# Node tiles of 125 nodes, runs of 128 edges for five nodes, counts side by side in PSUM

## The chip, the core and the metric

The kernel runs on one core of a Trainium2 chip. The metric is the time of one execution on the device in microseconds; the median of three runs of the kernel before is 553.25 us (553.09 to 553.95). Engines are named as in the profile: PE multiplies matrices, PEld loads PE's weights, DVE and ACT work on rows of elements, POOL issues the indirect transfers, SP's queue issues the plain transfers and the transposes.

## What is computed

One graph layer and one expert layer, each added to its input:

```
x = x + gnn(layernorm(x))              # 3125 nodes, 256 features
    deg  = number of edges of each src ; h = x @ W.T
    out[s] = sum over edges (s, d):  deg[s]^-0.5 * deg[d]^-0.5 * h[d]
x = x + moe(layernorm(x))              # 8 experts, the 2 likeliest of each node
```

There are 53,125 edges in the list, sorted by their destination, and one more loop for each node. An edge is a pair of node numbers; nodes have 17 edges in the list on average. The expert layer takes a softmax over 8 logits, picks two experts for each node and runs two 256x256 products with a gelu between them.

## The kernel before

**Node tiles.** The 3125 nodes lie in 25 tiles (`NT`) of 128 lanes: 24 full ones, and a last one with 53 nodes and 75 empty lanes. `X` holds them as 128 lanes x 25 tiles x 256 features.

**Edges.** Each edge becomes one number, `dst * 3200 + src` (L858 to L860, DVE), which goes to a table in memory (SP's queue, L491). A run is a row of 128 successive entries of that table, and belongs to four successive destination nodes (`GROUP = 4`). There are 25 x 32 = 800 runs (`NG`), and each starts where the first edge of its four nodes stands. To find these starts, DVE compares the largest value of each 128-entry chunk with the 800 bounds, in `NH = 7` columns of 128 (L877, L878, one pair of instructions for each column), POOL gathers one chunk for each bound (L617, seven transfers), DVE scans them (L931 to L938), and POOL gathers the 800 runs (L624, seven transfers). PE turns the starts into one row (L1350) and DVE takes the largest difference from it (L943 to L948), which gives the number of rounds: one, if no four nodes have more than 128 edges. The same number is the count of passes of the edge loop below.

**Degrees.** Between these steps DVE writes pairs of one-hot matrices for 16 chunks of sources at a time (L907), 26 times, and PE multiplies them (L1339) into a table of degrees.

**Features.** 25 tiles are normalised, transposed and multiplied by W (L1361, L1371), split in two halves of 16 bits and kept (L750, L992). After it PE transposes the gathered runs (L1427), and DVE splits each edge into the lane of its source and a key: tile of the source and place among the four destinations (L1029 to L1036).

**Edge loop.** For each tile of 128 destinations (t = 0 to 24), 32 runs are counted. For a run DVE writes two one-hot matrices: `hotlow`, 128 edges x 128 source lanes, and `hotkey`, 128 edges x 100 keys (`COLS` = 25 source tiles x 4 nodes), 16 runs at a time (L1047). PE multiplies them (L1403): the result is the number of edges from each source lane to each key. Four runs (`SETW`) share a PSUM bank; they are written interleaved, 4 neighbouring columns of each run for each source tile, so that 25 x 16 counts lie in the order in which ACT copies them to `CNT` (L762). A set of four runs is one copy, 8 copies make a tile. SP's queue then transposes the 128 x 3200 counts (L508) into `AT`; `CNT` has two buffers and four banks. From t = 6 (`SHIFT`) on PE also aggregates, behind every second set (L1385): ten products of 128x128 counts and 128x256 features, five times in a tile, and DVE adds each to `X` (L1056). The five tiles that a step of this works through are aggregated together, and the step waits for their transposes. PE's order is written out: two sets, one aggregate, two sets, one aggregate, and so on.

**Routing.** Five chunks of five tiles. PE transposes the normalised rows (L1443) and computes logits (L1451), DVE picks the two experts in a chain of short instructions (`pick`), computes the row numbers (`place`), and POOL sends each tile's rows to two places (L683, ten transfers a chunk). Empty lanes exist in the last tile alone: in the last chunk `pick` multiplies by `live` (L1134), and `place` adds a large number (L1151), so that their rows fall out of bounds.

**Experts and end.** 56 tiles of rows are loaded, multiplied (L1498, L1510) and returned (L692). SP's queue loads the returned rows in five transfers (L558), DVE adds them to `X` in 50 instructions (L1294, L1296), and five transfers and two small ones store the result (L563 to L566).

## Time and profile before

| | |
|---|---|
| median of three runs | 553.25 us |
| the profiled execution: time, span from first to last instruction | 553.2 us, 551.5 us |
| mean granted clock of PE | 0.825 |
| busy: PE, PEld, DVE, ACT, POOL | 389.5, 327.8, 405.8, 256.6, 173.6 us |
| chain that ended last: PE, DVE, SP's queue, DMA | 49%, 20%, 10%, 6% |

The busy times are sums over stages with different limits; which engine sets the time has to be read from each stage. The chain of waits goes back from the last instruction, at each step to what released it. An instruction's row gives its start, its duration, the engine, the line and in brackets the idle time before it with what ended it. On DVE and ACT the next instruction can start before the one ahead has ended, so that the distance of two starts is somewhat shorter than a duration.

### The profile page before, as it was taken

The numbers are of one execution on the slowest core, as the hardware profiler recorded it, in microseconds if no ns is written. First come the engines' busy times: TensorE is split into PE (matmuls) and PEld (weight loads), VectorE is DVE, ScalarE is ACT, GpSimd is POOL, SyncE is SP. The second block draws the span as 40 slices with busy tenths as digits, with TensorE's granted clock in tenths as the row PEclk, the third lists the DMA queues.
The fourth block names the chain that finished last, engine by engine and source line by source line (L and its number), as shares of the span: only waits on it lengthen the run. The fifth ranks groups of instructions, "written<-read, shape, count | busy, mean of one in ns | idle before, by whom it ended". The sixth has DMA issues, their size and how long they took to land.

```text
span 551.5 us, 12528 instructions
## 1 busy us (share of the span) xinstructions
PE 389.5 (71%) x3866; PEld 327.8 (59%) x3866; DVE 405.8 (74%) x926; ACT 256.6 (47%) x659; POOL 173.6 (31%) x213
## 2 busy tenths in 40 slices
PE   2255899546899999999999676340049999999200
PEld 1153787334699999999988576340047677777100
DVE  3999966699788888888656877769944556555196
ACT  0797069447455555555500133371046667777100
POOL 4136036540000000000000107767707888555300
PEclk9998579866699999999999755555569999999755
DMA  6911000038667665755692202222435777965396
GB/s 213 376 46 31 1 2 0 11 81 179 121 120 121 122 120 121 121 121 121 120 280 86 86 13 88 107 97 87 169 64 124 133 136 153 139 143 112 122 392 214
DMA packets 145864, 67.46 MB, mean 122 GB/s; under 512 B 122683, under 2 KB 138753, under 8 KB 145677
## 3 DMA queue, kind: packets, MB, share of 16 engines
q1 hardware_dynamic: 136012, 52.53, 40.6%
q0 software_dynamic: 5760, 14.14, 8.1%
q10 hardware_dynamic: 4032, 0.03, 0.9%
q8 instruction: 34, 0.56, 0.5%
q14 instruction: 26, 0.20, 0.1%
HBM read 21.18 MB, written 18.76 MB: 72 GB/s over the span
## 4 chain that ended last, share of the span: by engine, by line
PE 49%; DVE 20%; SPq 10%; issue 8%; DMA 6%; ACT 3%; POOL 2%; POOLq 0%; DVEq 0%; ACTq 0%
PE bank L1385 25%; SPq L542 8%; PE bank L1403 5%; PE bank L1371 4%; PE bank L1498 3%; DMA arena<-arena 3%; PE bank L1339 3%; PE bank L1510 3%; PE bank L1443 2%; DVE X L1294 2%; DVE X L1296 2%; DVE second L907 2%; SPq L464 2%; PE bank L1361 1%; POOL dispatched_rows L683 1%
## 5 line engine op out<-in xcount | busy, mean ns | idle before, releaser
L1385 PE MATMUL bank<-arena 128*128 128x256 f16 x1250 | 150.5, 274 | 1.9 <-DMA arena<-arena 1.9
L1385 PEld LDWEIGHTS bank<-arena 128*128 128x128 f16 x1250 | 118.9, 98 | 15.5 <-issue 2.1
L762 ACT ACTIVATE arena<-bank 128x400 f16<-128x400 f32 x200 | 88.1, 508 | 82.8 <-PE bank L1403 77.3
L1498 PE MATMUL bank<-arena 128*128 128x128 f16 x672 | 61.8, 228 | 28.4 <-DMA arena<-dispatched_rows 25.5
L1056 DVE SCALAR_TENSOR_TENSOR X<-bank,rsdown,X 128x256 f32<-128x256 f32 x125 | 58.0, 479 | 31.8 <-PE bank L1385 31.8
L1498 PEld LDWEIGHTS bank<-arena 128*128 x672 | 49.0, 99 | 41.2 <-issue 31.2
L692 POOL DMA_INDIRECT expert_rows<-arena x56 | 57.0, 1018 | 45.3 <-DVE arena L1275 34.5
L1403 PE MATMUL bank<-second,arena 128*128 128x100 f16 x800 | 57.5, 221 | 16.9 <-DVE second L1047 11.8
L1403 PEld LDWEIGHTS bank<-second,arena 128*128 128x128 f16 x800 | 49.3, 105 | 22.4 <-ACT arena L762 11.5
L1266 DVE SCALAR_TENSOR_TENSOR arena<-arena 128x256 f16<-128x256 f32 x56 | 28.7, 514 | 46.1 <-ACT arena L834 43.5
L1047 DVE TENSOR_TENSOR arena<-iotah,second 128x2048 f16<-128x2048 f16 x50 | 60.8, 1215 | 1.5 <-PE bank L1403 1.4
L683 POOL DMA_INDIRECT dispatched_rows<-arena x50 | 49.8, 996 | 37.6 <-DVE arena L1156 21.0
L645 POOL MEMSET done<- 1x1 f32 x1 | 0.1, 89 | 191.1 <-DVE X L1056 191.1
L829 ACT ACTIVATE arena<-bank,arena 128x128 f32<-128x128 f32 x112 | 45.1, 453 | 29.3 <-PE bank L1498 24.6
L1510 PE MATMUL bank<-arena 128*128 x336 | 47.7, 276 | 2.8 <-DVE arena L1266 2.3
L1047 DVE TENSOR_TENSOR second<-keytab,second 128x1600 f16<-128x1600 f16 x50 | 49.2, 984 | 0.0
L1510 PEld LDWEIGHTS bank<-arena 128*128 128x128 f16 x336 | 27.6, 97 | 15.1 <-issue 4.9
L1339 PE MATMUL bank<-second 128*64 128x50 f16 x416 | 25.2, 224 | 10.9 <-DVE second L907 10.2
L1339 PEld LDWEIGHTS bank<-second 128*64 128x64 f16 x416 | 22.6, 149 | 13.8 <-DVE second L907 13.4
L834 ACT ACTIVATE arena<-arena 128x256 f16<-128x256 f32 x56 | 28.4, 508 | 1.8
L907 DVE TENSOR_TENSOR second<-iotah,second 128x1024 f16<-128x1024 f16 (+1 forms) x52 | 28.7, 617 | 0.5 <-PE bank L1339 0.5
L1275 DVE SCALAR_TENSOR_TENSOR arena<-bank,arena 128x256 f32<-128x256 f32 x56 | 26.7, 477 | 2.8 <-issue 2.1
(276 smaller groups left out, 519.8 us busy)
## 6 DMA issues: line engine op xcount, KB each, us to landing
arena<-expert_rows SPq DMA_DIRECT2D x5, 1280.0 KB, 12.3
arena<-in_L_ffn_w SPq DMA_DIRECT2D x16, 256.0 KB, 6.3
second<-in_L_ffn_w SPq DMA_DIRECT2D x16, 256.0 KB, 3.9
X<-in_x SPq DMA_DIRECT2D x4, 768.0 KB
out<-X SPq DMA_DIRECT2D x4, 640.0 KB
dispatched_rows<-arena SPq DMA_DIRECT2D x9, 130.0 KB
arena<-in_L_ffn_b SPq DMA_DIRECT2D x1, 1024.0 KB, 5.7
arena<-dispatched_rows SPq DMA_TRANSPOSE x56
```

Of the source, the lines that this page charges most:

```text
L542: sp.dma_start_transpose(xts[:, u, :, :], xs[bass.ds(row, P), 0:D].bitcast(F16)).then_inc(s_xt[u], 16)
L683: pool.indirect_dma_start(xs, bass.IndirectOffsetOnAxis(posI[:, t, w:w + 1], 0), rows16[:, c % RB, q, :].bitcast(I32), None, bounds_check= ...
L692: pool.indirect_dma_start(ybuf, bass.IndirectOffsetOnAxis(idxI[:, j:j + 1], 0), ysb[:, j % YR, :], None, bounds_check=2 * NP - 1, oob_is_e ...
L762: act.activation(CNT[:, t % 2, :].rearrange("p (a d) -> p a d", a=NT)[:, :, g * SD:(g + 1) * SD], bank[g % CB][:, 0:NT * SD].rearrange("p ...
L829: act.activation(hidf[:, j % 2, f * P:(f + 1) * P], bank[j % HB][:, f * P:(f + 1) * P], ACT.Gelu, bias=b1t[:, f, j:j + 1], scale=tab[:, 0, ...
L1047: last = dve.tensor_tensor(hot[:, s, :, :].rearrange("p w (c b) -> p w c b", b=2), table.rearrange("p (c b) -> p c b", b=2).unsqueeze(1).t ...
L1056: dve.scalar_tensor_tensor(X[:, a, :], half_slot(n), rsdown[:, a:a + 1], X[:, a, :], ALU.mult, ALU.add).then_inc(s_aa, 1)
L1339: last = mm(bank[7][0:DL, 0:DH], srclows[:, b % DR, c, :], srchighs[:, b % DR, c, :], start=False, stop=False)
L1385: last = mm(half_slot(n), AT[:, d % (2 * BT), c * BT + q, :], H[:, s, d, :], start=(j == 0 and s == 0), stop=(j == BT - 1 and s == 1))
L1403: last = mm(bank[g % CB][:, 0:NT * SD].rearrange("p (a d) -> p a d", a=NT)[:, :, w * GROUP:(w + 1) * GROUP], hotlow[:, g // SPS, g % SPS * ...
L1498: last = mm(bank[j % HB][:, f * P:(f + 1) * P], wparts[:, bass.ds(expert[j], 1), 0, sw, k * D + f * P:k * D + (f + 1) * P].rearrange("p e ...
L1510: last = mm(bank[3 + j % 4][:, 0:D], hid[:, j % HB, sh, k * P:(k + 1) * P], wparts[:, bass.ds(expert[j], 1), 1, sw, k * D:(k + 1) * D].rea ...
```

## The change

A tile now holds 125 nodes (`TN`), so that all 25 tiles are alike, and every tile has three empty lanes. A run belongs to five destination nodes (`GROUP = 5`), and there are 25 x 25 = 625 runs in `NH = 5` columns. `hotkey` has 126 columns (`KEYS`, one of them never matches) of which PE reads 125. A tile's 25 runs come in eight sets of 4, 3, 3, 3, 3, 3, 3 and 3 (`SETS`), the first 13 and the other 12 in one DVE step each. A run's 125 counts lie side by side in its bank, and ACT's copy brings them into the order of `CNT`: it reads five neighbouring counts, then jumps to the next run's.

A source's node number must be spread to 128 lanes for each tile. For this DVE has three more instructions ahead of the edge values: the number of the tile by a product and a shift, and the number plus three times the tile. DVE clears lanes 96 to 127 of `X` at the start, in five instructions, and the loads of `x` wait for them; before, POOL cleared one tile. The loads and stores of `X` and the loads of the returned rows are split into lanes 0 to 111 and lanes 112 to 124. `live` and the large number are applied in every chunk, to all five tiles. Two small transfers that cleared returned rows fall away, and POOL clears the three lanes of `CNT`.

```
-    GROUP = 4
-    GPT = P // GROUP
+    TN = N // NT
+    CUT = TN // 16 * 16
+    GROUP = 5
+    GPT = TN // GROUP
...
+    KEYS = COLS + COLS % 2
+    PER125 = 4195
+    SETS = (4, 3, 3, 3, 3, 3, 3, 3)
+    STEP = (sum(SETS[:SPS]), sum(SETS[SPS:]))
...
@@ sync @@
-            sp.wait_ge(s_pad, 3)
+            sp.wait_ge(s_pad, 2)
...
-            for a in range(0, FULL, 6):
-                sp.dma_start(X[:, a:a + 6, :],
-                             x[a * P:(a + 6) * P, :].rearrange("(t p) c -> p t c", p=P)).then_inc(s_x, 16)
...
+            for a in range(0, NT, BT):
+                part = rows_of(x[a * TN:(a + BT) * TN, :])
+                sp.wait_ge(s_lanes, a // BT + 1)
+                sp.dma_start(X[0:CUT, a:a + BT, :], part[0:CUT]).then_inc(s_x, 16)
+                sp.dma_start(X[CUT:TN, a:a + BT, :], part[CUT:TN]).then_inc(s_x, 16)
...
-                sp.dma_start(yplanes[:, c * BT:(c + 1) * BT, :, :], planes[:, c * BT:(c + 1) * BT, :, :]).then_inc(s_planes[c], 16)
+                sp.dma_start(yplanes[0:CUT, at, :, :], planes[0:CUT, at, :, :]).then_inc(s_planes[c], 16)
+                sp.dma_start(yplanes[CUT:TN, at, :, :], planes[CUT:TN, at, :, :]).then_inc(s_planes[c], 16)
...
-            sp.dma_start(out[FULL * P:FULL * P + cut, :], X[0:cut, FULL, :]).then_inc(s_out, 16)
-            sp.dma_start(out[FULL * P + cut:N, :], X[cut:TAIL, FULL, :]).then_inc(s_out, 16)
+                sp.dma_start(part[0:CUT], X[0:CUT, t:t + BT, :]).then_inc(s_out, 16)
+                sp.dma_start(part[CUT:TN], X[CUT:TN, t:t + BT, :]).then_inc(s_out, 16)
@@ gpsimd @@
-            pool.memset(X[:, FULL, :], 0.0).then_inc(s_pad, 1)
+            const(pool.memset(CNT.rearrange("p s (a d) -> p s a d", a=NT)[:, :, :, TN:P], 0.0))
@@ scalar @@
-                    act.activation(CNT[:, t % 2, :].rearrange("p (a d) -> p a d", a=NT)[:, :, g * SD:(g + 1) * SD],
-                                   bank[g % CB][:, 0:NT * SD].rearrange("p (a d) -> p a d", a=NT),
+                    first, sd = GROUP * sum(SETS[:g]), GROUP * SETS[g]
+                    act.activation(CNT[:, t % 2, :].rearrange("p (a d) -> p a d", a=NT)[:, :, first:first + sd].rearrange(
+                                       "p a (w d) -> p a w d", d=GROUP),
+                                   bank[g % CB][:, 0:NT * sd].rearrange("p (w a d) -> p a w d", a=NT, d=GROUP),
                                    ACT.Copy).then_inc(s_cc, 1)
@@ vector @@
+            for a in range(0, NT, BT):
+                dve.memset(X[TN // 32 * 32:P, a:a + BT, :], 0.0).then_inc(s_lanes, 1)
             dve.wait_ge(s_edges, 96)
...
+            link(dve.tensor_scalar(esrc[:], fsrc[:], float(PER125), None, ALU.mult))
+            link(dve.tensor_scalar(esrc[:], esrc[:], 19, None, ALU.arith_shift_right))
+            link(dve.scalar_tensor_tensor(fsrc[:], esrc[:], float(P - TN), fsrc[:], ALU.mult, ALU.add))
...
-                if c == NB - 1:
-                    link(dve.tensor_scalar(picked[:, BT - 1, :], picked[:, BT - 1, :], live[:], None, ALU.mult))
+                link(dve.tensor_scalar(picked[:], picked[:], live[:], None, ALU.mult))
...
-                if c == NB - 1:
-                    link(dve.tensor_scalar(ranks[:, BT - 1, :], ranks[:, BT - 1, :], dead[:], None, ALU.add))
+                link(dve.tensor_scalar(ranks[:], ranks[:], dead[:], None, ALU.add))
@@ tensor @@
-                        for w in range(SETW):
-                            last = mm(bank[g % CB][:, 0:NT * SD].rearrange("p (a d) -> p a d", a=NT)[:, :, w * GROUP:(w + 1) * GROUP],
-                                      hotlow[:, g // SPS, g % SPS * SETW + w, :], hotkey[:, g // SPS, g % SPS * SETW + w, :],
+                        s, first = g // SPS, sum(SETS[g // SPS * SPS:g])
+                        for w in range(SETS[g]):
+                            last = mm(bank[g % CB][:, w * COLS:(w + 1) * COLS],
+                                      hotlow[:, s, first + w, :], hotkey[:, s, first + w, 0:COLS],
```

The first place is DVE's order from the start of the program to the first reduction; `second` is the memory that holds the edges, and 104x512 is their layout. Before:

```order
L858 CAST second<-second 104x512
L859 CAST second<-second 104x512
L860 SCALAR_TENSOR_TENSOR second<-second 104x512
L863 TENSOR_REDUCE chmax<-second 104x4
L865 TENSOR_TENSOR second<-second 104x511
```

And now:

```order
L862 MEMSET X 32x1280 x5
L864 CAST second<-second 104x512
L865 CAST second<-second 104x512
L866 TENSOR_SCALAR second<-second 104x512
L867 TENSOR_SCALAR second<-second 104x512
L868 SCALAR_TENSOR_TENSOR second<-second 104x512
L869 SCALAR_TENSOR_TENSOR second<-second 104x512
L872 TENSOR_REDUCE chmax<-second 104x4
```

Five clears stand ahead of the first cast, and three instructions between the casts and the edge value.

The second place is PE's order in a tile of the edge loop that also aggregates; `bank0` to `bank3` take counts, `bank4` and `bank5` aggregates, the ISA and REGISTER_ALU rows set up waits. Before:

```order
L1403 MATMUL bank0<-second,arena 128x25x4 x4
L1401 REGISTER_ALU
L1403 MATMUL bank1<-second,arena 128x25x4 x4
L1392 ISA x2
L1381 ISA
L1385 MATMUL bank4<-arena 128x256 x10
L1401 REGISTER_ALU
L1403 MATMUL bank2<-second,arena 128x25x4 x4
```

And now:

```order
L1413 MATMUL bank0<-second,arena 128x125 x4
L1410 REGISTER_ALU
L1413 MATMUL bank1<-second,arena 128x125 x3
L1401 ISA x2
L1390 ISA
L1394 MATMUL bank4<-arena 128x256 x10
L1410 REGISTER_ALU
L1413 MATMUL bank2<-second,arena 128x125 x3
```

The order of sets and aggregates is the same; a set has 4 or 3 products of 125 columns in place of 4 of 100.

The third place is DVE's order in the first routing chunk, behind the sum of the two one-hots. Before:

```order
L1131 TENSOR_TENSOR arena<-arena 128x40
L1132 TENSOR_TENSOR arena<-arena 128x40
L1135 CAST arena<-arena 128x40
L1136 TENSOR_TENSOR arena<-arena 128x5
L1137 TENSOR_SCALAR arena<-arena 128x5
```

And now:

```order
L1140 TENSOR_TENSOR arena<-arena 128x40
L1141 TENSOR_TENSOR arena<-arena 128x40
L1142 TENSOR_SCALAR arena<-arena 128x40
L1143 CAST arena<-arena 128x40
L1144 TENSOR_TENSOR arena<-arena 128x5
```

L1142 is the product with `live`, which only the last chunk had; the large number comes back in the same way a few instructions later.

## Rows read from the trace of the kernel before

**Rows 1.** Stretch 163.8 to 274: us, busy PE, PEld, DVE, ACT, POOL, clock, DMA, GB/s.

```profile
163.80:274.00 110.20, 110.20 (x1313) 101.03 (x1311) 97.03 (x142) 57.29 (x129) 0.00 (x0) 1.00 0.64 121
```

**Rows 2.** Timeline of PE in the edge loop: start us, us, line, operation, count.

```profile
159.84 0.52 PE L1403 MATMUL bank<-second,arena 128*128 128x100 f16 x8
160.20 1.25 PE L1385 MATMUL bank<-arena 128*128 128x256 f16 x10
161.29 0.52 PE L1403 MATMUL bank<-second,arena 128*128 128x100 f16 x8
```

**Rows 3.** Chain of waits, transposes, first and last of three: start us, us, what.

```profile
118.97 6.35 DMA arena<-arena
...
137.08 5.72 DMA arena<-arena
```

**Rows 4.** Chain of waits from 14 us, one of seven turns.

```profile
14.29 0.66 DVE second L877
...
14.97 0.60 DVE cg L878
...
15.59 0.66 DVE second L877
```

**Rows 5.** Timeline of POOL, fourth chunk's first transfer; in brackets the wait before it.

```profile
373.61 0.97 POOL L683 DMA_INDIRECT dispatched_rows<-arena  x1 [2.91 <-DVE arena L1109]
```

**Rows 6.** Chain of waits, first microseconds.

```profile
0.82 0.53 POOL second L572
...
1.97 0.33 POOL X L576
```

**Rows 7.** Timeline of DVE, the casts of the edges.

```profile
6.29 0.43 DVE L858 CAST second<-second 104x512 f32<-104x512 int32 x1 [6.29 <-DMA second<-in_src]
...
7.09 0.69 DVE L860 SCALAR_TENSOR_TENSOR second<-second 104x512 f32<-104x512 f32 x1
```

**Rows 8.** Chain of waits from 105 to 109 us.

```profile
105.23 1.06 PE bank L1427 x7
...
107.90 0.59 DVE second L1032
...
108.51 1.00 DVE second L1033
```

**Rows 9.** Timeline of POOL at 12.3 us.

```profile
12.30 0.85 POOL L611 MEMSET arena<- 128x896 f32 x1 [5.97 <-DVE arena L871]
```

**Rows 10.** Waits of ACT, 40 to 80 us: total us, times, longest.

```profile
ACT deg L739 <- PE bank L1356: 19.7, 1, 19.7
```

**Rows 11.** Chain of waits from 30 to 50 us.

```profile
37.97 2.33 DVE arena L931 x7
...
42.79 3.15 PE bank L1350 x14
```

**Rows 12.** Timeline of DVE at 48 us, with the wait before it.

```profile
48.00 1.18 DVE L907 TENSOR_TENSOR second<-iotah,second 128x1024 f16<-128x1024 f16 x2 [0.51 <-PE bank L1339]
```

**Rows 13.** Timeline of DVE in the edge loop, half a tile.

```profile
116.26 1.22 DVE L1047 TENSOR_TENSOR arena<-iotah,second 128x2048 f16<-128x2048 f16 x1
117.40 0.98 DVE L1047 TENSOR_TENSOR second<-keytab,second 128x1600 f16<-128x1600 f16 x1
```

**Rows 14.** Costliest groups, the copy of counts: total busy us, mean ns, idle before.

```profile
L762 ACT ACTIVATE arena<-bank 128x400 f16<-128x400 f32 x200 | 88.1, 508 | 82.8 <-PE bank L1403 77.3 <-DMA arena<-arena 5.5
```

**Rows 15.** Timeline of DVE at 10.3 us.

```profile
10.30 0.89 DVE L869 COPY arena<-bank 1x416 f32<-1x416 f32 x1 [0.49 <-PE bank L1310]
```

**Rows 16.** Timeline of PE in the expert stage.

```profile
504.15 1.07 PE L1498 MATMUL bank<-arena 128*128 128x128 f16 x12
```

**Rows 17.** Timeline of DVE in the last routing chunk.

```profile
378.20 0.23 DVE L1134 TENSOR_SCALAR arena<-arena 128x8 f32<-128x8 f32 x1
378.46 0.18 DVE L1135 CAST arena<-arena 128x40 f16<-128x40 f32 x1
```

**Rows 18.** Timeline of SP's queue, the last store.

```profile
548.43 0.91 SPq L566 DMA_DIRECT2D out<-X  x1
```

More of the change, by code:

```diff
@@ L41, in gnn_moe @@
     COLS = GROUP * NT
-    SETW = 4
-    SPT = GPT // SETW
-    SD = SETW * GROUP
-    STEP = 16
-    STEPS = GPT // STEP
-    SPS = STEP // SETW
+    KEYS = COLS + COLS % 2
+    PER125 = 4195
+    assert all(s * PER125 >> 19 == s // TN for s in range(NP)) and NP * PER125 < 1 << 24
+    SETS = (4, 3, 3, 3, 3, 3, 3, 3)
+    SPT = len(SETS)
+    STEPS = 2
+    SPS = SPT // STEPS
+    STEP = (sum(SETS[:SPS]), sum(SETS[SPS:]))
+    STEPW = max(STEP)
     NS = NT * SPT
@@ L63, in gnn_moe @@
     EPS = 1e-5
-    CONSTS = 14
-    assert NT % BT == 0 and NB % 2 == 1 and EP >= E and KD == 2 and NT * P == NP
+    CONSTS = 16
+    assert NT % BT == 0 and NB % 2 == 1 and EP >= E and KD == 2 and TN * NT == N and GPT * GROUP == TN == 125 and sum(SETS) == GPT
     ctx = ExitStack()
@@ L198, in gnn_moe @@
         hself = late(P, [5, D], F32)
-        hotkey = late(P, [STEPS, STEP, COLS], F16)
+        hotkey = late(P, [STEPS, STEPW, KEYS], F16)
         winI = late(P, [NG], I32)
@@ L295, in gnn_moe @@
         s_x = sem("x_loaded")
+        s_lanes = sem("empty_lanes_cleared")
         s_w = sem("small_weights_loaded")
@@ L522, in _ @@
             sp.dma_start(xs[NE * REG:NE * REG + P, :], zrow[:]).then_inc(s_zero, 16)
-            for a in range(2 * N, 2 * NP, P):
-                n = min(P, 2 * NP - a)
-                sp.dma_start(ybuf[a:a + n, :], zrow[0:n, 0:D].bitcast(F32)).then_inc(s_zero, 16)
             sp.wait_ge(s_tail, 1)
@@ L1293, in _ @@
                     dve.wait_ge(s_xup, t + 1)
-                    link(dve.scalar_tensor_tensor(X[:, t, :], yplanes[:, t, 0, :], cw[:, t, 0:1], X[:, t, :],
-                                                  ALU.mult, ALU.add))
-                    dve.scalar_tensor_tensor(X[:, t, :], yplanes[:, t, 1, :], cw[:, t, 1:2], X[:, t, :],
-                                             ALU.mult, ALU.add).then_inc(s_fin, 1)
+                    for k in range(2):
+                        add = dve.scalar_tensor_tensor(X[0:TN, t, :], yplanes[0:TN, t, k, :], cw[0:TN, t, k:k + 1],
+                                                       X[0:TN, t, :], ALU.mult, ALU.add)
+                        if k == 0:
+                            link(add)
+                    add.then_inc(s_fin, 1)
         @block.tensor
```

38 lines of the change are left out of this document (17 added, 21 removed).

## The prediction

> **What bounds the kernel now.** I read the chain of waits first, then the busy times by stretch, then the timelines of the engines that the chain names. In the edge loop from 163.8 to 274 us PE is busy all the time at a granted clock of 1.00 (its level of 2.4 GHz), DVE 97 of 110 us, ACT 57 [rows 1]: PE is the bound there. Within a tile, eight count products take 0.36 us from their start to that of the next aggregate, and an aggregate of ten products 1.09 us [rows 2]; four and five of them make 1.44 + 5.45 = 6.9 us a tile. Ahead of that stretch the chain runs through three transposes, one behind the other (118.97 to 142.8 us), with ACT's copies between them [rows 3]: nothing that PE saves there moves the end. The first 55 us are a chain of DVE instructions that wait for each other, seven turns of which search the first chunks [rows 4]. In routing, POOL's transfers are the bound inside a chunk, but at the fourth chunk POOL stands idle for 2.91 us until DVE has placed the rows [rows 5], so that what DVE does longer up to there moves the end.
>
> **The sum** goes against the profiled execution, 553.2 us (span 551.5 and 1.7 around it), which is the median of the runs, 553.25, to 0.05.
>
> *1. Start.* The SP queue no longer waits for POOL's clear of one tile (0.33 us and the gap behind it [rows 6]), so the edges land 0.35 us earlier, at 5.94 in place of 6.29 [rows 7]. But DVE first clears five pieces of 1280 elements, and the trace has no such instruction. Two rows with 800 elements bound it: 0.59 us where two elements go through in a cycle, 1.00 where one does [rows 8]. Their difference is 1.03 ns an element at one a cycle, and 0.18 us fixed; spaced 0.08 closer than they last, as DVE's are (1.14 us from start to start of 1.22 in the edge loop, below), five clears take 3.8 us or 7.1. POOL's clear of 896 elements in 0.85 us [rows 9], 0.95 ns an element, is the nearest row and lies by the slow end, which I take. DVE begins at about 0.9 us, as POOL does (0.82), and reaches the first cast at 8.0, which is 1.7 late; at the fast end it would be done before the edges, 0.35 early. The Trainium skill, VectorE: DVE Perf Modes, section Zero memsets can be issued as uint32 (trn2), says that a memset takes one cycle for each element whatever its type; no run here shows it on DVE, and by it the clears are at the slow end too. The three new instructions cost two casts' worth (0.43 + 0.03) and one like L860 (0.69 + 0.03): 1.64 us, up to 2.2 if the conversions go one a cycle. Together +3.3, from +1.3 to +3.9. The loads of `X` now wait for the clears, and they have cover: ACT, their reader, waits 19.7 us for the degrees after it has read them all [rows 10].
>
> *2. Search.* Two of seven turns fall away, 1.30 us each from start to start [rows 4]: -2.6. Two of seven scans go, 2.33 / 7 each: -0.67. PE's row of starts has 10 instructions for 14, 0.9 us less of 3.15 [rows 11], and the wait of 0.51 us that DVE had behind it [rows 12] goes; DVE's next instructions are queued right behind it, so nothing is late in its place. Five other instructions that go one element a cycle shrink: two from 896 to 640, one from 384 to 128, two from 799 to 624, at 1.03 ns: -1.15. Sum -4.9, or -4.4 if the wait stays.
>
> *3. Before the loop.* PE transposes five pieces for seven, 1.06 x 2/7 = -0.3 [rows 8]. DVE's eight instructions on 800 runs now have 625: two at one a cycle -0.36, three at two a cycle -0.27, two that write pairs -0.36. Sum -1.3. 625 is odd: if that took the two-a-cycle rate from the last five, they would cost 0.23 more each (three) and 0.47 (two), and the sum is +1.0. I take the first, since an odd row still splits into two nearly equal halves; this is a guess, with both ends kept.
>
> *4. First tiles.* DVE's one-hots of a tile have 25 x 128 elements for 32 x 128 and 25 x 126 for 32 x 100. At two a cycle (1.22 - 0.98 us for 448 elements more [rows 13], 0.53 ns each) that is -0.48 and -0.03 a tile. Only the first tile of it lies on the chain; later the transposes set the pace, and these are not touched: they move all 128 x 3200 counts as before. ACT copies 3125 counts a tile for 3200 in as many instructions (508 ns for 400 [rows 14]), -0.1 for the chain. Sum -0.6. ACT's reads now jump after every five counts, 75 or 100 times a copy. For nothing: the present copies read in one line but jump 25 times at the writing side, and take 508 ns for 400 counts all the same. Against: DVE's copy of 416 elements from PSUM that writes every fourth place takes 0.89 us [rows 15], where 416 at one a cycle make 0.18 + 0.43 = 0.61, so 0.7 ns a jump. That is up to 70 ns a copy, and 20 copies stand on the chain (four ahead of the first transpose, eight ahead of each of the next two): from 0 to +1.4. I take 0.
>
> *5. Full speed.* 100 columns take 45 ns (0.36 / 8) and 256 take 109 (1.09 / 10) [rows 2]: 0.41 ns a column, so 125 columns take 55. A tile then needs 25 x 55 = 1.38 us of counts in place of 1.45, -0.07. Tiles 7 to 24 run at this speed, 18 of them (110.2 us and 6.9 each give 16 in the stretch of [rows 1], two lie ahead): -1.2. DVE, with 5 aggregate sums and 0.5 us less of one-hots a tile, stays below PE. Bounds: at 52 ns, which is 125 columns at 2.4 GHz and nothing else, -2.7; at the 89 ns that a 128-column product takes in the expert stage (1.07 / 12) [rows 16], 2.2 us a tile and +14. In the same 45 ns the trace loads new weights for every product; I stay with that line.
>
> *6. Routing.* One product with `live` and one addition more in each of four chunks, 0.26 us from start to start for 8 elements [rows 17] and a little more for 40, 0.27: 8 x 0.27 = +2.2. DVE's instructions depend on each other, and POOL's idle time at the fourth chunk [rows 5] hands the delay on whole; behind it POOL has the chunk's other nine transfers queued, one behind the other, and hides nothing. Low end +1.1, if ACT's part covers half.
>
> *7. End.* The loads of returned rows come in ten pieces for five, first pieces smaller; DVE waits for the first, and all bytes together are the same: 0. At the very end one store fewer is issued; the last issue took 0.91 us [rows 18] and its landing partly hid it: -0.3 (0 to -0.9). The two small clears of SP's queue that fall away are not on the chain: 0.
>
> Sum: 3.3 - 4.9 - 1.3 - 0.6 - 1.2 + 2.2 - 0.3 = -2.8, so 550.4 us.
>
> **Rivals.**
> - *The products become bound by their own issue.* Each of the 25 runs loads new weights, and the 128-column products of the expert stage are 89 ns apart [rows 16]. If 125 columns fell there, the full-speed tiles would take 0.78 us more, 18 x 0.78 + 1.2 - 2.8 = +12.4: 565.6, slower. It decides from 64 ns a product, where 2.8 us are used up. Against it: the expert stage takes its weights from addresses in registers, and the 45 ns of [rows 2]. The Trainium skill, TensorE: Matmul & The Clock Gate, section Back-to-back issue gap, puts a stream of weight loads and products of 128 columns at about 81 ns each; the trace's 45 ns at 100 columns do not agree, and by 81 ns the time would be 562.
> - *ACT's scattered reads.* If every element, not every jump, paid 0.7 ns, a copy would cost 0.27 us more, and 20 of them +5.5: 555.9, slower. At full speed it hides, since ACT has half of its time free [rows 1]. It decides from 0.14 us a copy. Against it: five of six steps are to a neighbour.
> - *DVE's clears go two elements a cycle*: 2.0 us less, 548.4.
> - *The odd 625 costs the rate*: 552.7, no change.
> - *The saving is lost in the transposes.* Two of the three on the chain last 6.35 and 5.72 us for the same bytes [rows 3]; if tile 0 comes earlier but shares the queues differently, or two rounds of small costs (ACT's jumps, loads of `X`) add up, some 2 us go: 552.4.
> - *Not what it says*: if five nodes had over 128 edges, a second round would double the loop. Counted from the inputs, the fullest five have 114: excluded.
>
> **Chances and range.** A difference under 0.2%, 1.1 us, cannot be told from none. Forecast 0.48; fast clears 0.13; odd 625 0.10; lost in the transposes 0.14; ACT's reads 0.08; issue bound 0.07. Faster by over 0.2% takes 0.42 of the forecast, the fast clears, and half of the saving that is lost: 0.62. Slower takes the two rivals of that side and 0.03 of the upper tail, where the jumps meet the odd size: 0.18. No change is the rest, 0.20. The range goes from 546.9, the fast clears with products of 52 ns (-1.5 on term 5), to 554.1, the odd size with the jumps' 1.4 us on top; the two slow rivals stay outside.
>
> **What will show it.** The first cast at 8.0 us and the edge loop's first one-hots 2.9 us earlier; five turns of search; a count product of 55 ns at full clock, and 6.83 us a tile; ACT's copies at about 0.48 us for 375 counts and 0.62 for 500; the fourth chunk's POOL wait longer by 2. I am wrong if a count product takes over 64 ns, if ACT's copies of 375 take over 0.6 us, if the clears end before the edges, or if the transposes of the first tiles take another time.

## The result and the profile after

The changed kernel takes 555.79 us (median of 10 runs, 554.58 to 556.79) for 553.17 us before (10 runs): a ratio of 1.0048, with an interval of 1.0035 to 1.0062. It is slower by 2.6 us; the forecast was 550.4 us, faster by 2.8. The profiled execution took 556.5 us, span 554.8, which is 3.3 us above that of before.

The same places in the two traces show where the time went (us from the start of the span; the last column is what the change has gained or lost up to there):

| place | before | after | difference |
|---|---|---|---|
| first cast of the edges (DVE) | 6.29 | 7.85 | +1.6 |
| edge values | 7.09 | 10.29 | +3.2 |
| first transposes of features (PE) | 71.53 | 69.66 | -1.9 |
| first one-hots of the edge loop (DVE) | 112.18 | 110.14 | -2.0 |
| first aggregate (PE) | 142.92 | 138.87 | -4.1 |
| last aggregate added, end | 309.11 | 304.80 | -4.3 |
| last transfer of routing, end (POOL) | 399.38 | 397.66 | -1.7 |
| last transfer of the experts, end (POOL) | 517.20 | 515.30 | -1.9 |
| first returned row added (DVE) | 524.43 | 524.42 | 0.0 |
| last returned row added, end (DVE) | 547.43 | 550.41 | +3.0 |

Up to the end of the experts the kernel is 1.9 us ahead. Behind that it loses 4.9 us up to the last add (1.9 before the first add, 3.0 from there to the last), and 0.3 more until the end of the span.

This is the timeline of DVE at the start (start us, us, line, operation, shape):

```profile
1.33 1.12 DVE L862 MEMSET X<- 32x1280 f32 x1 [1.33 <-PEq L1541]
...
6.70 1.12 DVE L862 MEMSET X<- 32x1280 f32 x1 [0.21 <-issue]
7.85 0.43 DVE L864 CAST second<-second 104x512 f32<-104x512 int32 x1
...
10.29 0.69 DVE L869 SCALAR_TENSOR_TENSOR second<-second 104x512 f32<-104x512 f32 x1
...
17.49 0.65 DVE L886 TENSOR_SCALAR second<-bank,thr 128x416 f32<-128x416 f32 x1
...
18.80 0.65 DVE L886 TENSOR_SCALAR second<-bank,thr 128x416 f32<-128x416 f32 x1
```

Five clears take 1.12 us each, and each begins 1.34 us after the one before; the casts begin when they are over. A turn of the search takes 1.31 us, as in [rows 4], and there are five.

The two casts that write pairs stand last before the edge loop (the same view):

```profile
107.20 1.46 DVE L1044 CAST second<-second 128x1250 f16<-128x1250 int32 x1
108.57 1.44 DVE L1045 CAST second<-second 128x1250 f16<-128x1250 f32 x1
```

They write 1250 numbers in 1.46 and 1.44 us; before, 1600 numbers took 0.99 us each (costliest groups of before: total us, mean ns):

```profile
L1036 DVE CAST second<-second 128x1600 f16<-128x1600 f32 x1 | 1.0, 995 | 0.0
L1035 DVE CAST second<-second 128x1600 f16<-128x1600 int32 x1 | 1.0, 994 | 0.0
```

From here the loop starts, and the chain of waits goes through its transposes, first and last of three (start us, us, what):

```profile
116.44 4.86 DMA arena<-arena
...
133.32 5.43 DMA arena<-arena
```

They answer to [rows 3]: 4.86 and 5.43 us for 6.35 and 5.72, with the same bytes. All three together take 15.1 us for 16.7. PE at full clock (start us, us, line, operation, count):

```profile
162.94 0.50 PE L1413 MATMUL bank<-second,arena 128*128 128x125 f16 x6
163.28 1.25 PE L1394 MATMUL bank<-arena 128*128 128x256 f16 x10
164.37 0.33 PE L1413 MATMUL bank<-second,arena 128*128 128x125 f16 x3
```

Six products of 125 columns stand 0.34 us ahead of the aggregate, 57 ns each; the aggregate takes 1.09 us as in [rows 2]. The copies of counts (total us, mean ns):

```profile
L765 ACT ACTIVATE arena<-bank 128x375 f16<-128x375 f32 x175 | 77.8, 510 | 31.9 <-PE bank L1413 31.9
```

375 counts take 510 ns, where 400 took 508 [rows 14]. In routing, POOL waits for DVE at the third and at the fourth chunk (in brackets the wait before the transfer):

```profile
356.03 0.97 POOL L685 DMA_INDIRECT dispatched_rows<-arena  x1 [2.43 <-DVE arena L1163]
...
371.90 0.97 POOL L685 DMA_INDIRECT dispatched_rows<-arena  x1 [3.28 <-DVE arena L1118]
```

At the fourth it is 3.28 us for 2.91 [rows 5], at the third 2.43 us for 0.82, as the row of before shows:

```profile
358.11 0.97 POOL L683 DMA_INDIRECT dispatched_rows<-arena  x1 [0.82 <-DVE arena L1156]
```

The end is on DVE, the adds of the returned rows (ten adds in a row of the timeline, in brackets the wait ahead of them):

```profile
524.42 4.67 DVE L1302 SCALAR_TENSOR_TENSOR X<-arena,X 125x256 f32<-125x256 f32 x10 [12.19 <-DMA arena<-expert_rows]
529.68 4.67 DVE L1302 SCALAR_TENSOR_TENSOR X<-arena,X 125x256 f32<-125x256 f32 x10 [0.59 <-DMA arena<-expert_rows]
535.19 4.67 DVE L1302 SCALAR_TENSOR_TENSOR X<-arena,X 125x256 f32<-125x256 f32 x10 [0.84 <-DMA arena<-expert_rows]
540.90 4.67 DVE L1302 SCALAR_TENSOR_TENSOR X<-arena,X 125x256 f32<-125x256 f32 x10 [1.04 <-DMA arena<-expert_rows]
545.74 4.67 DVE L1302 SCALAR_TENSOR_TENSOR X<-arena,X 125x256 f32<-125x256 f32 x10 [0.17 <-DMA arena<-expert_rows]
```

Ten adds take 4.67 us. Each chunk comes 4.8 to 5.7 us behind the one before, so DVE waits at every chunk. Before, it waited at the first alone, and the 50 adds took 23.0 us:

```profile
524.43 0.48 DVE L1294 SCALAR_TENSOR_TENSOR X<-arena,X 128x256 f32<-128x256 f32 x1 [10.31 <-DMA arena<-expert_rows]
...
546.95 0.48 DVE L1296 SCALAR_TENSOR_TENSOR X<-arena,X 128x256 f32<-128x256 f32 x1
```

The chain of waits of the changed kernel says the same:

```profile
526.17 19.54 DMA arena<-expert_rows
...
545.74 0.49 DVE X L1302
```

For 19.54 us the end hangs on the loads of returned rows. What these loads do can be read in the windows from 526 to 529 us, in which nothing else moves (stretch: us, busy PE, PEld, DVE, ACT, POOL, clock, DMA share, GB/s), first before:

```profile
526.00:529.00 3.00, 0.00 (x0) 0.00 (x0) 2.89 (x7) 0.00 (x0) 0.00 (x0) 0.50 1.02 395
```

and after:

```profile
526.00:529.00 3.00, 0.00 (x0) 0.00 (x0) 2.89 (x7) 0.00 (x0) 0.00 (x0) 0.50 1.08 209
```

In both the 16 DMA engines are busy all the time, but they move 209 GB/s in place of 395. These 3 us are at the low end: from 521 to 530 us, ahead of the first store, it is 236 GB/s, and a chunk of 1.28 MB every 5.33 us (the mean distance of the adds above) makes 240. The bytes of all loads are nearly the same; they move at about 0.6 of the rate.

### The profile page after: what moved, and what is told of

Same layout as the page of the kernel before. It is cut to its first block, busy times and chain, and to the rows that moved or that the text cites. A ratio compares the mean times of both kernels' runs of the same rounds, so it can differ in the third digit from the quotient of the medians.

```text
span 554.8 us, 12181 instructions
## 1 busy us (share of the span) xinstructions
PE 389.3 (70%) x3685; PEld 326.0 (59%) x3685; DVE 400.1 (72%) x936; ACT 258.4 (47%) x659; POOL 168.7 (30%) x208
## 4 chain that ended last, share of the span: by engine, by line
PE 54%; DVE 18%; DMA 8%; issue 7%; ACT 5%; SPq 4%; POOL 2%; ACTq 0%; POOLq 0%; DVEq 0%
PE bank L1394 25%; PE bank L1508 8%; PE bank L1520 7%; PE bank L1413 5%; DMA arena<-expert_rows 4%; DMA arena<-arena 3%; PE bank L1348 3%; DVE second L916 2%; PE bank L1453 2%; PE bank L1380 2%; SPq L543 2%; POOL dispatched_rows L685 2%; SPq L561 1%; ACT second L756 1%; DMA arena<-dispatched_rows 1%
## 5 line engine op out<-in xcount | busy, mean ns | idle before, releaser
L765 ACT ACTIVATE arena<-bank 128x500 f16<-128x500 f32 (+1 forms) x200 | 89.8, 520 | 79.4 <-PE bank L1413 73.6
L1065 DVE SCALAR_TENSOR_TENSOR X<-bank,rsdown,X 128x256 f32<-128x256 f32 x125 | 58.4, 481 | 39.4 <-PE bank L1394 37.2
L1413 PE MATMUL bank<-second,arena 128*128 128x125 f16 x625 | 57.7, 236 | 15.0 <-DVE second L1056 9.7
L1413 PEld LDWEIGHTS bank<-second,arena 128*128 128x128 f16 x625 | 45.9, 106 | 22.8 <-ACT arena L765 11.1
L833 ACT ACTIVATE arena<-bank,arena 128x128 f32<-128x128 f32 x112 | 45.1, 453 | 28.9 <-PE bank L1508 25.5
L1056 DVE TENSOR_TENSOR arena<-iotah,second 128x1664 f16<-128x1664 f16 (+1 forms) x50 | 49.2, 983 | 3.0 <-PE bank L1413 2.8
L1056 DVE TENSOR_TENSOR second<-keytab,second 128x1638 f16<-128x1638 f16 (+1 forms) x50 | 48.6, 971 | 0.0
L1302 DVE SCALAR_TENSOR_TENSOR X<-arena,X 125x256 f32<-125x256 f32 x50 | 22.5, 482 | 15.7 <-DMA arena<-expert_rows 14.8
L1348 PEld LDWEIGHTS bank<-second 128*64 128x64 f16 x416 | 23.2, 152 | 12.8 <-DVE second L916 12.4
```

Source lines behind the costliest of these rows:

```text
L765: act.activation(CNT[:, t % 2, :].rearrange("p (a d) -> p a d", a=NT)[:, :, first:first + sd].rearrange("p a (w d) -> p a w d", d=GROUP), ...
L833: act.activation(hidf[:, j % 2, f * P:(f + 1) * P], bank[j % HB][:, f * P:(f + 1) * P], ACT.Gelu, bias=b1t[:, f, j:j + 1], scale=tab[:, 0, ...
L1056: last = dve.tensor_tensor(hot[:, s, 0:STEP[s], :].rearrange("p w (c b) -> p w c b", b=2), table.rearrange("p (c b) -> p c b", b=2).unsque ...
L1065: dve.scalar_tensor_tensor(X[:, a, :], half_slot(n), rsdown[:, a:a + 1], X[:, a, :], ALU.mult, ALU.add).then_inc(s_aa, 1)
L1348: last = mm(bank[7][0:DL, 0:DH], srclows[:, b % DR, c, :], srchighs[:, b % DR, c, :], start=False, stop=False)
L1413: last = mm(bank[g % CB][:, w * COLS:(w + 1) * COLS], hotlow[:, s, first + w, :], hotkey[:, s, first + w, 0:COLS], start=True, stop=True)
```

## Experiments

"Returned rows" are the rows that the experts send back and that are added at the end. Ratios are to the kernel before on the same chip, with 95% intervals. The runs stand on four chips, on which the kernel before took 552.7 to 553.5 us (medians), so that kernels of different chips are best compared by their ratios; a difference of 0.2% in the ratio is about the width of an interval to one side.

**1. The loads of returned rows.**

```
-                sp.dma_start(yplanes[0:CUT, at, :, :], planes[0:CUT, at, :, :])
-                sp.dma_start(yplanes[CUT:TN, at, :, :], planes[CUT:TN, at, :, :])
+                sp.dma_start(yplanes[:, at, :, :], planes[:, at, :, :])
```

*t_full*, one transfer of 128 lanes for a chunk. 

> The changed kernel, but the returned rows of a chunk come in one transfer of 128 lanes as before, and two small transfers clear the rows of the empty lanes beforehand. In the changed kernel the last adds end 3.0 us later than before although the experts end 1.9 us earlier; its five chunks of returned rows come 5.2 to 5.7 us apart, where 10 adds take 4.7. Theory A: a load of 112 lanes is itself slow. Theory B: the 13-lane piece is what is late. Theory C: ten transfers cost more than five. All three expect the adds to follow each other without waits again, and about 5.2 us less: 550.6 us. A fourth, that something else makes the end late (the adds over 125 lanes, the stores in two pieces): 555.8 us, or little less.

Measured: 551.07 us, ratio 0.9966 (0.9949 to 0.9984). DVE adds without a wait behind the first:

```profile
521.62 23.00 DVE L1304 SCALAR_TENSOR_TENSOR X<-arena,X 125x256 f32<-125x256 f32 x50 [10.57 <-DMA arena<-expert_rows]
```

and the loads run at the old rate (the first store joins them at 526.3 us; in the 3 us before that, they move 373 GB/s):

```profile
526.00:529.00 3.00, 0.00 (x0) 0.00 (x0) 2.89 (x8) 0.00 (x0) 0.00 (x0) 0.50 1.05 409
```

*t_112*, the first of the two loads alone:

```
-                sp.dma_start(yplanes[CUT:TN, at, :, :], planes[CUT:TN, at, :, :])
```

> The changed kernel without the five 13-lane loads of returned rows; lanes 112 to 124 of the result are left wrong. Theory A (a load of 112 lanes is slow): DVE still waits at each chunk, and only a tenth of the bytes goes, so 553 to 555 us. Theory B (the 13-lane piece is late) and theory C (ten transfers for five): no waits, 550.6 us.

Measured: 552.48 us, ratio 0.9978 (0.9963 to 0.9992), 1.4 us above t_full and under what theory A gave. The rate shows why:

```profile
526.00:529.00 3.00, 0.00 (x0) 0.00 (x0) 2.89 (x7) 0.00 (x0) 0.00 (x0) 0.50 1.06 266
```

A load of 112 lanes is slow by itself (266 GB/s; 261 from 523 to 527 us, ahead of the first store). But with a tenth of the bytes gone a chunk takes 4.8 us, just what ten adds take, so that DVE waits 0.32 us once:

```profile
522.73 14.08 DVE L1301 SCALAR_TENSOR_TENSOR X<-arena,X 125x256 f32<-125x256 f32 x30 [11.77 <-DMA arena<-expert_rows]
537.13 9.25 DVE L1301 SCALAR_TENSOR_TENSOR X<-arena,X 125x256 f32<-125x256 f32 x20 [0.32 <-DMA arena<-expert_rows]
```

I had left that cover out. By its time alone this run cannot tell A from B; the rate decides. Theory A holds: the 13 lanes cost mainly because their bytes come on top of a rate that was just enough, which the next two runs bear out.

*t_112_16*, a second piece of 16 lanes:

```
-                sp.dma_start(yplanes[CUT:TN, at, :, :], planes[CUT:TN, at, :, :])
+                sp.dma_start(yplanes[CUT:P, at, :, :], planes[CUT:P, at, :, :])
```

> The changed kernel, with the second piece of each chunk of returned rows 16 lanes (112 to 127) for 13. Theory A (a load of 112 lanes is slow) and theory C (ten transfers for five): as the changed kernel, 555 to 556 us. Theory B (13 is the wrong number): 550.6 us.

Measured: 554.18 us, ratio 1.0017 (1.0001 to 1.0033). 13 lanes are worse than 16 by some 1.6 us, under what theory A gave, but two thirds of the loss stay (3.1 of 4.7 us above t_full), and DVE waits at four chunks of five. The two small transfers of t_full clear the three empty lanes here too, and in the runs with 128 lanes below.

*b_112_16*, the kernel before with pieces of 112 and 16 lanes (`at` stands for its five tiles):

```
-                sp.dma_start(yplanes[:, at, :, :], planes[:, at, :, :])
+                sp.dma_start(yplanes[0:112, at, :, :], planes[0:112, at, :, :])
+                sp.dma_start(yplanes[112:P, at, :, :], planes[112:P, at, :, :])
```

> The kernel before, with its load of returned rows split into 112 and 16 lanes, nothing else changed. Theories A and C: the chunks come some 5.4 us apart, the adds wait for them, and the time is 3 to 5 us longer, 556 to 558 us. Theory B: 553.2 us, no change.

Measured: 555.94 us, ratio 1.0052 (1.0034 to 1.0070), 2.4 us above before on the same chip, a little under the 3 to 5 us that A gave. The chunks come 5.1 to 5.2 us apart:

```profile
524.77 0.48 DVE L1295 SCALAR_TENSOR_TENSOR X<-arena,X 128x256 f32<-128x256 f32 x1 [12.28 <-DMA arena<-expert_rows]
...
530.01 0.48 DVE L1295 SCALAR_TENSOR_TENSOR X<-arena,X 128x256 f32<-128x256 f32 x1 [0.57 <-DMA arena<-expert_rows]
...
535.14 0.48 DVE L1295 SCALAR_TENSOR_TENSOR X<-arena,X 128x256 f32<-128x256 f32 x1 [0.46 <-DMA arena<-expert_rows]
```

This one edit alone, without the new tiling, makes the old kernel slower. Its pieces are 112 and 16 lanes; 112 and 13 were not tried there.

*t_ten*, two transfers of 128 lanes for each chunk, of three tiles and of two:

```
+                for a, b in ((c * BT, c * BT + 3), (c * BT + 3, (c + 1) * BT)):
+                    sp.dma_start(yplanes[:, a:b, :, :], planes[:, a:b, :, :])
```

> The changed kernel with the returned rows of a chunk loaded in two transfers of 128 lanes each (three tiles and two). Theory A (lanes): 84 ns a packet and no wait at later chunks, 551 us. Theory C (the number of transfers): chunks over 4.8 us apart, 554 to 556 us.

Measured: 550.49 us, ratio 0.9952 (0.9929 to 0.9975), with no wait behind the first. Theory C falls.

*t_64_64*, *t_96_32* and *t_125*, the same lines with other lanes:

```
+                sp.dma_start(yplanes[0:64, at, :, :], ...);  sp.dma_start(yplanes[64:P, at, :, :], ...)
+                sp.dma_start(yplanes[0:96, at, :, :], ...);  sp.dma_start(yplanes[96:P, at, :, :], ...)
+                sp.dma_start(yplanes[0:TN, at, :, :], ...)
```

> The changed kernel with each chunk of returned rows in two pieces of 64 lanes. If any piece of fewer than 128 lanes is slow: packets of 120 ns and more, DVE waits at each chunk, 553 us or more. If only pieces are slow whose lanes 16 engines share unevenly over the memory's lanes (112 is seven for each), 64 is four for each and may be fast: 84 ns, 551 us.

> The changed kernel with each chunk of returned rows in pieces of 96 and 32 lanes, six and two for each of 16 engines. If every piece under 128 lanes is slow: over 110 ns a packet, 552 us or more. If 112 is special: 84 ns, 551 us.

> The changed kernel with each chunk of returned rows in one transfer of 125 lanes. Theory: a transfer is dealt out to fewer engines if 16 does not divide its lanes, so this is the slowest: chunks come at about a third of the rate (5 engines for 16), some 10 us apart for 3.3 with 128 lanes, and the end is 20 to 30 us later: 570 to 580 us. By the Trainium skill (DMA: Bandwidth & Descriptors, section Why a DMA increments its semaphore by 16 and not by 1) the number of engines is the largest up to 16 that divides the lanes, 5 here. Rival: 125 lanes go as 128 do: 551 us.

Measured: 559.01 us, ratio 1.0104 (1.0074 to 1.0133); 556.17 us, 1.0050 (1.0007 to 1.0094); 578.84 us, 1.0462 (1.0432 to 1.0492). The same window of the three, in this order:

```profile
526.00:529.00 3.00, 0.00 (x0) 0.00 (x0) 2.89 (x7) 0.00 (x0) 0.00 (x0) 0.50 1.07 223
```

```profile
526.00:529.00 3.00, 0.00 (x0) 0.00 (x0) 2.81 (x7) 0.00 (x0) 0.00 (x0) 0.50 1.06 249
```

```profile
526.00:529.00 3.00, 0.00 (x0) 0.00 (x0) 0.87 (x2) 0.00 (x0) 0.00 (x0) 0.50 0.33 128
```

With 64 and 96 lanes all engines are busy and the rate is low, as with 112: 112 is not special. With 125 lanes a third of the engines is busy (0.33, 5 of 16), and chunks come 10.0 us apart:

```profile
528.10 4.67 DVE L1304 SCALAR_TENSOR_TENSOR X<-arena,X 125x256 f32<-125x256 f32 x10 [16.91 <-DMA arena<-expert_rows]
538.12 4.67 DVE L1304 SCALAR_TENSOR_TENSOR X<-arena,X 125x256 f32<-125x256 f32 x10 [5.35 <-DMA arena<-expert_rows]
```

That share of 5 in 16 is what the Trainium skill states (DMA: Bandwidth & Descriptors, section Why a DMA increments its semaphore by 16 and not by 1). The Trainium skill's page SBUF — State Buffer, section Door 1: The DMA port swizzle, says that the rate depends on how many of the memory's 16 ports the lanes reach, and that 64 lanes reach half of them; 223 GB/s for 409 agrees with it. For 96 and 112 lanes no run here shows which engine writes which lane, so why these are slow stays open. It is not that an engine is slow whenever lanes are missing: with 125 lanes each of the five moves 25.6 GB/s (128 / 5), about as much as each of sixteen with 128 lanes (395 / 16, 24.7); with 112 lanes it is 16.6 each.

**2. The terms of the sum, on top of t_full.**

*f_mask*, empty lanes masked by tables:

```
-                link(dve.tensor_tensor(picked[:], hot1[:], hot2[:], ALU.add))
-                link(dve.tensor_scalar(picked[:], picked[:], live[:], None, ALU.mult))
+                link(dve.scalar_tensor_tensor(picked[:], hot1[:], sign[:], hot2[:], ALU.mult, ALU.add))
...
-                link(dve.tensor_scalar(ranks[:], ranks[:], dead[:], None, ALU.add))
```

> The changed kernel with loads of returned rows of 128 lanes (551.07 us in its own run), and the empty lanes masked without an instruction in a chunk: the large number is added once to the table of offsets, and two numbers of a lane (-4 or 0, +1 or -1) make both picks of an empty lane equal and their sum zero. Ten DVE instructions go, two in each chunk. Theory: in the changed kernel POOL's last transfer of routing lies 2.6 us later, counted from the start of routing, than before, and the path goes through DVE at the chunks; so 2.0 to 2.6 us less, 548.5 to 549 us. Rival: the experts' start is set by another queue, and the instructions are hidden: 551 us.

Measured: 548.38 us, ratio 0.9929 (0.9904 to 0.9954), 2.0 us under t_full by the ratios. From the first to the last transfer of routing the trace shows 68.0 us for 69.9 in t_full. POOL's waits at the third and fourth chunk go back to 0.82 and 3.01 us:

```profile
353.77 0.97 POOL L689 DMA_INDIRECT dispatched_rows<-arena  x1 [0.82 <-DVE arena L1165]
...
369.37 0.97 POOL L689 DMA_INDIRECT dispatched_rows<-arena  x1 [3.01 <-DVE arena L1122]
```

*f_clear*, the clears on POOL:

```
-                dve.memset(X[TN // 32 * 32:P, a:a + BT, :], 0.0).then_inc(s_lanes, 1)
+                pool.memset(X[TN // 32 * 32:P, a:a + BT, :], 0.0).then_inc(s_lanes, 1)
```

> The changed kernel with loads of returned rows of 128 lanes (551.07 us), and the five clears of X made by POOL behind its constants in place of DVE ahead of the casts; the loads of X stand behind the store of the edge table. Theory: the first cast moves from 7.85 to about 5.95 us and everything on DVE's chain behind it: 1.9 us less, 549.2 us. Rival: the later loads of X make ACT late by more than its wait of 19.7 us for the degrees, or the start is caught up at the search: 551 us or more.

The loads of `X` move in this kernel too, as said. Measured: 551.75 us, ratio 0.9981 (0.9967 to 0.9994): no gain. The first cast came at 5.75 us, but beside POOL's clears (7.00 to 13.36 us) one DVE instruction took three times as long as in the changed kernel (1.35 us for 0.43), while the five behind it took their usual 0.68 to 0.69:

```profile
6.71 0.51 DVE L871 TENSOR_SCALAR second<-second 104x512 int32<-104x512 f32 x1
7.25 1.35 DVE L872 TENSOR_SCALAR second<-second 104x512 int32<-104x512 int32 x1
```

and at 39.4 us DVE waited 1.90 us for the gathered chunks, whose transfers now lay beside the loads of weights, which come behind those of `X` (issued until 34.0 us; in the changed kernel until 27.6):

```profile
29.78 9.57 DMA arena<-edge_table,cgI
```

*f_pair*, 626 runs in the pairs:

```
-                pair = lambda a: a.unsqueeze(2).to_broadcast([P, NG, 2])
+                pair = lambda a: a.unsqueeze(2).to_broadcast([P, NG + 1, 2])
```

> The changed kernel with loads of returned rows of 128 lanes (551.07 us), and the two instructions that write the numbers of 625 runs in pairs made even, 626 runs (the last one holds a constant); two clears of one column are added, off the path. In the changed kernel these two took 1.46 and 1.44 us for 1250 numbers, where 1600 took 0.99 before. Theory: an odd count costs the rate of two a cycle, and 1252 numbers take 0.8 us: 1.3 us less, 549.8 us. Rival: something else about these two is slow (where the data lie): no change in them, 551 us.

Measured: 551.86 us, ratio 0.9979 (0.9962 to 0.9996): no gain. The two casts did become short,

```profile
107.81 0.96 DVE L1048 CAST second<-second 128x1252 f16<-128x1252 int32 x1
108.69 0.79 DVE L1049 CAST second<-second 128x1252 f16<-128x1252 f32 x1
```

so an odd count costs the rate there. But from the first transpose to the first aggregate 25.5 us went by in place of 22.4. The traced execution took 553.63 us, 1.8 above the median, in part by the clock (below). *f_all*, the edits together: 

> The four edits in one kernel: loads of returned rows of 128 lanes, masks in tables, clears on POOL, 626 runs in the pairs. If each gain lies on the path by itself, 551.1 - 2.3 - 1.9 - 1.3 = 545.6 us. If they share a wait, or the experts' stage takes some of it back, between 546 and 550 us.

Measured: 550.88 us, ratio 0.9959 (0.9942 to 0.9975): less gain than f_mask alone, though the difference is hardly clear of the intervals. The clears on POOL and the pairs are in it, which by themselves ended 0.15% and 0.13% above t_full (f_clear and f_pair).

*g_act*, f_mask with the clears on ACT:

```
+            for a in range(0, NT, BT):
+                act.activation(X[low:P, a:a + BT, :].rearrange("p a (h c) -> p (a h) c", c=P),
+                               zerosh[low:P, :].unsqueeze(1).to_broadcast([P - low, 2 * BT, P]), ACT.Copy).then_inc(s_lanes, 1)
```

> The kernel with loads of 128 lanes and masks in tables (548.38 us in its own runs), and the five clears of X made by ACT, which has nothing to do from 2.5 to 18.9 us, by copies of a table of zeros; the loads of X stand where they stood in the changed kernel. Theory: the first cast moves from 7.85 to about 5.8 us without the two costs that showed when POOL cleared (a DVE instruction of 1.35 us for 0.43 beside POOL's clears, and a wait of 1.9 us for the gathered chunks, whose transfers came behind the loads of X); all behind it comes 2.0 us earlier: 546.4 us. Rival: the gathered chunks land no earlier, and the start is caught up there: 548.4 us.

Measured: 547.69 us, ratio 0.9895 (0.9880 to 0.9910), the lowest here. Against f_mask this is 1.9 us by the ratios, as the theory has it, and 0.7 by the medians, so the 2.0 us arrive in whole or in part. DVE did not wait for the gathered chunks. In the traced executions (548.91 us for f_mask's 547.97) its first transposes of features stand at 67.94 us for 69.66, as expected, but its first one-hots of the edge loop at 109.03 for 109.75: 1 us was lost in the features there. *g_pair* and *g_best*: 

> The kernel with loads of 128 lanes and masks in tables (548.38 us), and 626 runs in the two instructions that write pairs. With 626 these two took 1.6 us less and the first one-hots came 5.79 us after PE's transposes of the runs for 7.47, but the time did not fall. Theory: what was lost was chance of that run, in the transposes of the first tiles (25.5 us from the first transpose to the first aggregate, for 22.4): 546.7 us. Rival: starting the loop 1.7 us earlier puts its first transposes into other transfers, and they take it back each time: 548.4 us or more.

> Loads of 128 lanes, masks in tables, clears on ACT and 626 runs in the pairs, in one kernel. If the gains add up, 548.4 - 2.0 - 1.7 = 544.7 us; if the first tiles' transposes take the start back, 548 us.

Measured: 549.43 us, 0.9922 (0.9910 to 0.9935), and 547.73 us, 0.9901 (0.9887 to 0.9915). With the pairs as without (f_mask 0.9929, g_act 0.9895): what they save before the loop does not arrive. The way from the first transpose to the first aggregate took 23.2 to 25.5 us in the four kernels with 626, 22.3 to 22.7 in those without. The difference lies in the transposes of the first tile: ACT, which needs their buffer for a later tile, gets it 5.0 us after they start without the 626, and 6.2 to 8.3 us with them. Why is open.

A part of what differs between runs here is the clock. The windows of f_mask and f_pair, whose programs are alike up to this place (the clock is the third number from the end):

```profile
70.00:72.00 2.00, 2.00 (x11) 1.82 (x10) 1.32 (x6) 1.32 (x4) 0.00 (x0) 0.70 0.03 8
72.00:74.00 2.00, 2.00 (x13) 1.69 (x11) 0.55 (x2) 1.70 (x5) 0.65 (x1) 1.00 0.00 0
74.00:76.00 2.00, 1.89 (x12) 1.39 (x11) 1.48 (x5) 1.73 (x6) 1.33 (x3) 1.00 0.00 0
```

```profile
70.00:72.00 2.00, 2.00 (x9) 1.80 (x8) 1.34 (x6) 1.34 (x4) 0.00 (x0) 0.50 0.00 0
72.00:74.00 2.00, 2.00 (x7) 1.54 (x6) 0.00 (x0) 0.89 (x3) 0.00 (x0) 0.50 0.03 8
74.00:76.00 2.00, 2.00 (x12) 1.68 (x11) 0.81 (x2) 1.26 (x4) 0.73 (x1) 0.90 0.00 0
```

Both begin the features at 69.7 us at the level of 1.2 GHz, with PE busy all the time; one is at the level of 2.4 GHz from 72 us on, the other reaches it only in the stretch from 74. Of this, 1.5 us were left when PE transposed the runs (102.28 and 103.83 us).

*g_psum*, PE writes interleaved and ACT reads in a line:

```
-                            last = mm(bank[g % CB][:, w * COLS:(w + 1) * COLS],
+                            last = mm(bank[g % CB][:, 0:SETS[g] * COLS].rearrange("p (a d) -> p a d", a=NT)[:, :, w * GROUP:(w + 1) * GROUP],
```

> The kernel with loads of 128 lanes and masks in tables (548.38 us), but PE writes the counts of a set interleaved, as the kernel before did (five neighbouring columns of each run for each source tile), and ACT reads them in one line. All the rest of the new tiling stays. If ACT's jumps cost what the changed kernel's copies suggest (510 ns for 375 counts, where 400 in one line took 508, so some 25 ns a copy), the copies take about 485 ns and 20 of them on the chain give 0.5 us: 547.9 us, hardly to be told from 548.4. Rival: PE's scattered writes are slower at 125 columns than at 100, a count product takes more than 57 ns, and the 18 tiles at full speed lengthen: over 549 us.

Measured: 555.25 us, ratio 1.0034 (1.0021 to 1.0047), 5.8 us above f_mask by the ratios (6.9 by the medians). ACT's copies are the same,

```profile
L769 ACT ACTIVATE arena<-bank 128x375 f16<-128x375 f32 x175 | 77.9, 510 | 35.9 <-PE bank L1418 35.9
```

but six products now stand 0.41 us ahead of the aggregate, 68 ns each for 57:

```profile
158.21 0.58 PE L1418 MATMUL bank<-second,arena 128*128 128x125 f16 x6
158.62 1.26 PE L1399 MATMUL bank<-arena 128*128 128x256 f16 x10
```

From the first aggregate to the last sum the loop takes 171.6 us for 165.7 in f_mask, 5.9 more; 18 tiles of 25 products at 11 ns make 5.0 of them. The rival held: without the counts side by side the new tiling is slower than the kernel before.

## Why the prediction was wrong

The step that failed is term 7, the end, taken at -0.3 us and measured at +5.2: the loads of returned rows were given their old rate. The rest of the sum said -2.5 us up to the end of the experts, and the trace shows -1.9; with the loads of 128 lanes the kernel took 551.07 us, against 550.4. That the rest came out so near is in part luck: terms 3, 4 and 5 were off by +1.8, -1.4 and +0.9 us, and two stretches for which the sum had nothing gained 0.6 us (features) and 0.2 us (experts).

1. *Start: +3.3, measured +3.2.* The clears went near the slow end, 6.5 us from first to last (7.1 taken). Fast clears, a rival, are out. The pieces of the estimate were off and made up for each other: DVE began at 1.33 us for the 0.9 taken, a clear lasted 1.12 us for 1.50, and the next came 0.22 us behind its end in place of 0.08 before it. The three new instructions took 1.64 us, as taken.
2. *Search: -4.9.* From the edge values to the first transposes of features the change gained 5.1 us.
3. *Before the loop: -1.3, measured +0.5* from the transposes of the runs to the first one-hots (7.42 us for 6.95). Of the 1.8 us missed, 1.3 are the odd 625, which I had as a rival at 0.10: the two that write pairs took 0.46 us more each, where 0.18 less was forecast. It took the rate from these two only; the three others kept it (0.49 us for 0.58). The other 0.5 us is PE: five transposes took 1.29 us, where seven had taken 1.09 and 0.3 less was forecast, at a granted clock of 0.54 (near its level of 1.2 GHz) in the stretch from 102.7 to 104.0 us, for 0.94 before; in both kernels PE had nothing to do for 2.7 us ahead of them.
4. *First tiles: -0.6, measured -2.0.* Up to the first transpose 0.5 us were gained, about as forecast. The transposes of the first tiles took 1.6 us less, which no step of mine gave; that they might take another time stood among the signs of being wrong. ACT's jumps cost nothing, as taken: 510 ns with them and 510 without in g_psum.
5. *Full speed: -1.2, measured -0.3.* A product took 57 ns where 55 were forecast, which leaves 0.03 us a tile in place of 0.07. The issue bound is out. (Its limit was reckoned wrong: 2.8 us over 18 tiles of 25 products are 6 ns each, so that 61 ns use up the gain, not 64.)
6. *Routing: +2.2, measured +2.6.* The size was right, the place was not: I put it on POOL's wait at the fourth chunk, which grew by 0.4 us; 1.6 came at the third and 0.6 ahead of the first transfer. f_mask takes the ten instructions away and gets 2.0 us back by the ratios, 1.9 of them in routing by the trace.
7. *End: -0.3, measured +5.2.* "DVE waits for the first, and all bytes together are the same: 0." The bytes were the same and the rate was not. Before, the five loads ran at 395 GB/s and were far ahead of DVE; at some 240 GB/s a chunk of 1.28 MB comes 4.8 to 5.7 us behind the last one, later than ten adds end (4.67 us). The first chunk comes later too: 9.1 us lie between the last transfer of the experts and the first add, for 7.2 before and 7.5 in t_full. I had looked at where the transfers stand in the queue and how many bytes they move, but had not asked what a split by lanes does to their rate, and had set no bound for it, though the trace of before has no load of 112 lanes of this size. t_full, t_112, t_ten and b_112_16 show that it is this edit: undone, it gives 4.7 us of the median back (4.5 by the ratios); made alone, with 16 lanes for 13, it costs the old kernel 2.4. The last 0.3 us, behind the last add, stay in t_full; the stores are in two pieces there as well, and no run tests them.

Freed of the split alone, the new tiling is 0.34% faster than before (t_full: 1.9 us by the ratio, 2.4 by the medians), near the 2.8 us that were forecast. Freed of the masks in each chunk and of DVE's clears too, it is 1.05% faster (g_act).

## What to carry to other kernels

When a change splits a transfer by lanes, its rate is a new unknown, whatever the bytes: bound it, and ask how much slack the reader has. Load all 128 lanes where the source can be padded, even if three of them are never read; here it was worth some 4.5 us. A gain in one stage (the pairs, the earlier start) has to be followed to the next wait before it is put into a sum.

## What was not expected of the hardware

- Loads of 112 lanes keep all DMA engines busy and move 266 GB/s, pieces of 96 and 32 lanes 249, pieces of 64 lanes 223, loads of 128 lanes 395 to 409. With 125 lanes five engines work, each at the rate that one of sixteen has with 128 lanes (25.6 and 24.7 GB/s).
- Two casts that write each of 625 numbers twice take 1.46 and 1.44 us; with 626 they take 0.96 and 0.79. Other instructions on 625 numbers kept their rate.
- PE's products of 125 columns take 57 ns when the columns are side by side and 68 ns when they are written in groups of five; in groups of four, 100 columns took 45 [rows 2].
- A DVE instruction beside clears on POOL took 1.35 us for 0.43; the five behind it, which take 0.68 to 0.69 us without the clears, took no longer.
